# Halved low parts, a transposed dense load and reordered gram and layer-1 steps in a one-core DLRM tower

**Profile.** The page is one execution under the profiler, slowest core; times in us unless marked ns, Lnnn a source line. Parts: engine busy times, 40 slices in busy tenths (PEclk is TensorE's granted clock), DMA queues, the critical chain, the costliest instruction groups (busy, mean ns, idle before and its releaser), DMA issues.

```text
span 103.0 us, 2459 instructions
## 1 busy us (share of the span) xinstructions
PE 97.0 (94%) x1022; PEld 86.9 (84%) x1022; DVE 65.9 (64%) x105; ACT 41.8 (41%) x61; POOL 59.5 (58%) x63
## 2 busy tenths in 40 slices
PE   5799999999999999999999999699999899989991
PEld 5587888888888888888989999599999799978991
DVE  5699999999989999999960332572121533124131
ACT  0980623953972980970936232404222222100200
POOL 2777778778777777778777777777773000000000
PEclk9999999999999999999999999999999999999999
DMA  1999999949949938995111236764623002330000
GB/s 44 217 374 393 379 369 212 393 161 229 376 153 231 368 127 216 406 362 155 48 51 51 67 79 192 194 158 109 196 62 104 19 6 59 91 72 0 7 0 3
DMA packets 9152, 17.33 MB, mean 168 GB/s; under 512 B 4334, under 2 KB 4978, under 8 KB 9140
## 3 DMA queue, kind: packets, MB, share of 16 engines
q1 hardware_dynamic: 7058, 12.97, 39.2%
q0 software_dynamic: 1792, 3.67, 12.3%
q10 hardware_dynamic: 290, 0.53, 1.5%
HBM read 15.61 MB, written 1.55 MB: 167 GB/s over the span
## 4 chain that ended last, share of the span: by engine, by line
POOL 46%; PE 31%; issue 14%; DMA 5%; DVE 1%; ACT 1%; POOLq 0%
POOL vecs L315 46%; PE bank_ps L601 14%; PE bank_ps L618 7%; PE bank_ps L580 7%; DMA vecs<-tbl,idx 3%; PE bank_ps L559 2%; DMA idx<-ids 2%; PE bank_ps L629 1%; DVE h2T L416 1%; ACT XT L454 1%; DVE ids_y L421 0%; POOLq L135 0%
## 5 line engine op out<-in xcount | busy, mean ns | idle before, releaser
L315 POOL DMA_INDIRECT vecs<-tbl,idx x56 | 58.8, 1050 | 18.1 <-issue 16.5
L380 DVE TENSOR_SCALAR hot<-hot_id,row 128x1024 fp32r<-128x1024 int32 x40 | 27.2, 748 | 0.0
L454 ACT ACTIVATE XT<-bank_ps 128x512 f32<-128x512 f32 (+2 forms) x25 | 19.9, 913 | 16.2 <-PE bank_ps L559 16.2
L524 PE MATMUL bank_ps<-hot,high 128*128 128x512 f32 x80 | 26.3, 414 | 0.0
L524 PE MATMUL bank_ps<-hot,low 128*128 128x512 f32 x80 | 25.8, 408 | 0.0
L524 PEld LDWEIGHTS bank_ps<-hot,low 128*128 128x128 f32 x80 | 15.9, 198 | 3.5
L524 PEld LDWEIGHTS bank_ps<-hot,high 128*128 128x128 f32 x80 | 15.5, 200 | 3.3 <-DVE hot L391 0.3
L454 ACT ACTIVATE high<-raw 128x1024 fp32r<-128x1024 f32 (+1 forms) x14 | 12.7, 956 | 4.0 <-DMA raw<-hot_tables 4.0
L580 PE MATMUL bank_ps<-XT 128*54 128x54 f32 x512 | 13.4, 214 | 0.4 <-ACT XT L454 0.4
L580 PEld LDWEIGHTS bank_ps<-XT 128*54 128x54 f32 x512 | 13.1, 130 | 0.8 <-issue 0.7
L601 PE MATMUL bank_ps<-Z,w_sb 128*128 128x128 f32 x96 | 13.3, 275 | 0.0
(11 more groups left out here) (39 smaller groups left out, 67.4 us busy)
## 6 DMA issues: line engine op xcount, KB each, us to landing
raw<-hot_tables SPq DMA_DIRECT2D x10, 512.0 KB, 6.9
hot_id<-hot_ids SPq DMA_DIRECT2D x5, 512.0 KB, 4.6
scratch<-GT SPq DMA_DIRECT2D x16, 94.5 KB
vecs<-tbl,idx POOLq DMA_INDIRECT x56, 4.1
w_sb<-w SPq DMA_DIRECT2D x1, 768.0 KB, 7.4
Z<-scratch SPq DMA_DIRECT2D x16, 39.0 KB
raw<-hot_tables ACTq DMA_DIRECT2D x2, 256.0 KB, 4.0
raw<-hot_tables SPq DMA_DIRECT2D x2, 256.0 KB, 4.4
```

Of the source, the lines that this page charges most:

```text
L315: pool.indirect_dma_start(vecs[:, t % 2, slot - BASE, :], None, tables[f], bass.IndirectOffsetOnAxis(ap=idx[:, t, f:f + 1], axis=0),).then ...
L380: dve.tensor_scalar(hot[:, c, :, first * P:], hot_id[:, i % 2, :, first * P:], row[:, c:c + 1], None, ALU.is_equal).then_inc(hot_set, 1)
L454: return nc.scalar.activation(o, i, ACT.Copy)
L524: mm = nc.tensor.matmul(bank[PAIR_BANKS[i % 2][s]][:, first:, :].rearrange("p t b -> p (t b)"), part[:, i % 2, s, c, :], hot[:, c, s, firs ...
```

**Old kernel.**

| what | value |
|---|---|
| time, median of 3 runs | 104.88 us (104.8 to 105.05) |
| the profiled execution's own time, and its span | 104.76 us, 103.0 us |
| busy, TensorE / VectorE / ScalarE / GpSimd | 94% / 64% / 41% / 58% of the span |
| granted TensorE clock | 1.00 in every stretch |
| TensorE idle ahead of a turn of rows, released by a gather's DMA | 1.02 us, at 66.76 us |
| TensorE idle ahead of the second id row's spread, released by ScalarE (table load of 1.28 us ahead of it) | 0.65 us, at 4.30 us |
| GpSimd idle ahead of the first gather, released by the ids' DMA | 1.29 us, at 2.86 us |
| gathers on GpSimd | 56, 1.05 us each, 0.30 us between them |
| chain that ended last | GpSimd's gathers 46%, TensorE 31%, issue 14%, DMA 5% |

**Task.**

```python
all_vecs = jnp.concatenate([dense_proj[:, None, :], sparse_embs], axis=1)      # 512 x 27 x 128
interactions = jnp.einsum('bnd,bmd->bnm', all_vecs, all_vecs)
rows, cols = np.triu_indices(27, k=1)
z = jnp.concatenate([dense_proj, interactions[:, rows, cols]], axis=1)
h = jnp.concatenate([z, dense_proj], axis=1)                                    # 512 x 607
h = jnp.maximum(h @ W_top1 + b_top1, 0.0)                                       # 607 x 512
h = jnp.maximum(h @ W_top2 + b_top2, 0.0)                                       # 512 x 256
y = h @ W_top3                                                                  # 256 x 1
```

**Patch.** The low part of a pair is made in two halves of four chunks, with the second half behind the first four one-hot chunks. Both id rows are rounded on VectorE (the second was on ScalarE), and the last pad rows of Z are cleared on GpSimd. The dense vectors come transposed from the host in one load, straight into dT, and one ScalarE copy behind the second pair puts them into XT; TensorE transposes only gathered rows, in turns of 4, 4, 4 and 2. The second half of the last pair stands between the first and the second tile's grams, and the first turn of the last tile behind the third tile's grams. The last tile's dense passes of layer 1 (`lead`) are issued ahead of `three` of the tile before, into four PSUM banks. `two` of a late tile does not wait for the previous y; `three` does.

```diff
-WARM = (8, 8)
+WARM = (9, 8)
-BASE = 2 * sum(first == 0 for _, first in PAIRS)
+BASE = DENSE + 1
-def turns(t):
-    start = 2 * sum(t >= first for _, first in PAIRS)
-    return [range(b, min(b + 4, NVEC)) for b in range(start, NVEC, 4)]
+TURNS = [range(b, min(b + 4, NVEC)) for b in range(BASE, NVEC, 4)]
...
-        steps += [("pair", i, 0), ("high", i + 1), ("low", i + 1), ("hot", i + 1, 0), ("pair", i, 1), ("hot", i + 1, 1)]
-        steps += after_pair[i][:1] + [("pairout", i)] + after_pair[i][1:]
+        steps += [("pair", i, 0), ("high", i + 1), ("low", i + 1, 0), ("hot", i + 1, 0)]
+        steps += [("pair", i, 1), ("low", i + 1, 1), ("hot", i + 1, 1)]
+        steps += after_pair[i][:1] + [("pairout", i)] + after_pair[i][1:] + [("dense",)] * (i == 1)
...
-    steps += [("last", 0, range(CH))] + rows[2][:1] + [("lastout", 0)] + rows[2][1:2] + [("last", 1, range(HALF))]
-    steps += gram[0] + gram[1] + [("last", 1, range(HALF, CH))] + rows[2][2:] + [("lastout", 1), ("add",)] + rows[3][:1]
-    steps += gram[2] + one[0] + rows[3][1:2] + two[0] + one[1] + rows[3][2:] + three[0]
-    steps += gram[3] + two[1] + one[2] + three[1] + two[2] + three[2] + one[3] + two[3] + three[3]
+    steps += [("last", 0, range(CH))] + rows[2][:1] + [("lastout", 0), ("last", 1, range(HALF))] + rows[2][1:2]
+    steps += gram[0] + [("last", 1, range(HALF, CH))] + rows[2][2:] + [("lastout", 1), ("add",)]
+    steps += gram[1] + gram[2] + rows[3][:1] + one[0] + rows[3][1:2] + two[0]
+    steps += one[1][:-1] + rows[3][2:3] + one[1][-1:] + rows[3][3:] + three[0]
+    steps += gram[3] + two[1] + one[2] + three[1] + two[2] + [("lead", 3)] + three[2] + one[3] + two[3] + three[3]
...
+def h1_bank(t, u):
+    return (H1_BANKS + GRAM_BANKS)[u] if ("lead", t) in PROGRAM else H1_BANKS[u % 2]
...
             load_raw(2)
-            load_dense(0)
             load_raw(3)
-            load_dense(1)
             load_raw(4)
+            sp.dma_start(dT[:], dense).then_inc(dense_in, 16)
...
             save(0)
+            fetch(0)
             save(1)
-            fetch(0)
             fetch(1)
...
+            pool.wait_ge(ident_set, 2)
+            pool.memset(Z[96:128, :, :, KT - 1, :], 0.0).then_inc(pads_set, 1)
             pool.wait_ge(ids_in, 16)
...
-            def low_part(i):
+            def low_half(i, h):
+                part = slice(HALF * h, HALF * (h + 1))
                 for s in range(2):
                     n = 2 * i + s
-                    dve.wait_ge(high_set, part_done(n))
-                    dve.tensor_tensor(low[:, i % 2, s], raw[:, n % RAWS], high[:, i % 2, s].bitcast(F32),
+                    dve.wait_ge(high_set, high_done(n, h))
+                    dve.tensor_tensor(low[:, i % 2, s, part], raw[:, n % RAWS, part], high[:, i % 2, s, part].bitcast(F32),
                                       ALU.subtract).then_inc(low_set, 1)
...
-                dve.wait_ge(first_ids_in[0], 16)
-                dve.wait_ge(ids_cleared, 1)
-                copy(ids_r[0:1, 0, :], ids_i[0:1, :]).then_inc(ids_round[0], 1)
+                for s in range(2):
+                    dve.wait_ge(first_ids_in[s], 16)
+                    copy(ids_r[32 * s:32 * s + 1, s, :], ids_i[32 * s:32 * s + 1, :]).then_inc(ids_round, 1)
                 for n in GRAM_BANKS[1:]:
                     dve.memset(bank[n][:], 0.0).then_inc(gram_cleared, 1)
-                dve.memset(Z[96:128, :, :, KT - 1, :], 0.0).then_inc(pads_set, 1)
...
-                act.wait_ge(first_ids_in[1], 16)
-                act.wait_ge(ids_cleared, 1)
-                copy(ids_r[32:33, 1, :], ids_i[32:33, :]).then_inc(ids_round[1], 1)
...
+                if kind == "dense":
+                    act.wait_ge(dense_in, 16)
+                    copy(XT[:, :, :, DENSE].rearrange("p t (g j) -> p t j g", j=QUAD), dT[:]).then_inc(dense_set, 1)
...
+            def lead(t):
+                at = TILE_ORDER.index(t)
+                for u in range(UC):
+                    if u < 2:
+                        name, count = relu_done(TILE_ORDER[at - 1], u + 2)
+                        pe.wait_ge(h1_ready[name], count)
+                    else:
+                        name, count = evacuated(max(q for q in range(NK * TILES) if GRAM_BANKS[q % 3] == h1_bank(t, u)))
+                        pe.wait_ge(pulled[name], count)
+                    dense_part(t, u)
...
                     pe.wait_ge(h2_ready, VC * at)
-                    pe.wait_ge(y_ready, at)
+                    if not late(TILE_ORDER[at - 1]):
+                        pe.wait_ge(y_ready, at)
...
+                if n >= 1 and late(TILE_ORDER[n - 1]):
+                    pe.wait_ge(y_ready, n)
```

More of the change, by code:

```diff
@@ L72, in program @@
 def program():
-    rows = {t: [("rows", t, b) for b in range(len(turns(t)))] for t in range(TILES)}
+    rows = {t: [("rows", t, b) for b in range(len(TURNS))] for t in range(TILES)}
     after_pair = {0: rows[0][:1], 1: rows[0][1:3], 2: rows[0][3:] + rows[1][:1], 3: rows[1][1:2], 4: rows[1][2:]}
@@ L76, in program @@
     for i in range(NP - 1):
-        steps += [("pair", i, 0), ("high", i + 1), ("low", i + 1), ("hot", i + 1, 0), ("pair", i, 1), ("hot", i + 1, 1)]
-        steps += after_pair[i][:1] + [("pairout", i)] + after_pair[i][1:]
+        steps += [("pair", i, 0), ("high", i + 1), ("low", i + 1, 0), ("hot", i + 1, 0)]
+        steps += [("pair", i, 1), ("low", i + 1, 1), ("hot", i + 1, 1)]
+        steps += after_pair[i][:1] + [("pairout", i)] + after_pair[i][1:] + [("dense",)] * (i == 1)
     gram = {t: [("gram", t, k) for k in range(NK)] for t in range(TILES)}
-    one = {t: [("one", t)] for t in range(TILES)}
+    one = {t: [("one", t, u) for u in range(UC)] for t in range(TILES)}
     two = {t: [("two", t)] for t in range(TILES)}
     three = {t: [("three", t)] for t in range(TILES)}
-    steps += [("last", 0, range(CH))] + rows[2][:1] + [("lastout", 0)] + rows[2][1:2] + [("last", 1, range(HALF))]
-    steps += gram[0] + gram[1] + [("last", 1, range(HALF, CH))] + rows[2][2:] + [("lastout", 1), ("add",)] + rows[3][:1]
-    steps += gram[2] + one[0] + rows[3][1:2] + two[0] + one[1] + rows[3][2:] + three[0]
-    steps += gram[3] + two[1] + one[2] + three[1] + two[2] + three[2] + one[3] + two[3] + three[3]
+    steps += [("last", 0, range(CH))] + rows[2][:1] + [("lastout", 0), ("last", 1, range(HALF))] + rows[2][1:2]
[3 more added lines that the diff above has]
+    steps += gram[3] + two[1] + one[2] + three[1] + two[2] + [("lead", 3)] + three[2] + one[3] + two[3] + three[3]
     return steps
@@ L95, with high_done, low_done @@
 ROW_ENGINE = ["act" if PROGRAM.index(s) < OH_END or n % 2 else "dve" for n, s in enumerate(ROWS)]
-def part_done(n, half=1):
+def high_done(n, half=1):
     return 2 * half + n + 1 if n < 2 else n + 3
+def low_done(n, half=1):
+    return 4 * (n // 2) + 2 * half + n % 2 + 1
 def late(t):
@@ L173, in dlrm_tower @@
         ids_in = sem("ids_in")
-        dense_in = [sem(f"dense_in{t}") for t in range(TILES)]
+        dense_in = sem("dense_in")
         first_ids_in = [sem(f"first_ids_in{s}") for s in range(2)]
@@ L177, in dlrm_tower @@
         ids_cleared = sem("ids_cleared")
-        ids_round = [sem(f"ids_round{s}") for s in range(2)]
+        ids_round = sem("ids_round")
         ids_spread = sem("ids_spread")
@@ L187, in dlrm_tower @@
         w3_in = sem("w3_in")
-        gathered = [[sem(f"gathered{t}_{b}") for b in range(len(turns(t)))] for t in range(TILES)]
+        gathered = [[sem(f"gathered{t}_{b}") for b in range(len(TURNS))] for t in range(TILES)]
         ident_set = sem("ident_set")
@@ L231, in load_raw @@
                 if n >= RAWS:
-                    sp.wait_ge(low_set, part_done(n - RAWS))
+                    sp.wait_ge(low_set, low_done(n - RAWS))
                 sp.dma_start(raw[:, n % RAWS], hot_tables[n]).then_inc(raw_in[n % RAWS], 16)
[L235 to L238, removed]
             def save(t):
@@ L269, in _ @@
             sp.dma_start(w3_sb[:], w3).then_inc(w3_in, 16)
-            for t in range(2, TILES):
-                load_dense(t)
             sp.wait_ge(pads_set, 1)
@@ L304, in _ @@
                                base=0, pattern=[[-1, P]], channel_multiplier=1).then_inc(ident_set, 1)
+            pool.wait_ge(ident_set, 2)
+            pool.memset(Z[96:128, :, :, KT - 1, :], 0.0).then_inc(pads_set, 1)
             pool.wait_ge(ids_in, 16)
             for t in range(TILES):
-                for b, slots in enumerate(turns(t)):
+                for b, slots in enumerate(TURNS):
                     if t >= 2:
-                        before = max(n for n, s in enumerate(ROWS) if s[1] == t - 2
-                                     and set(turns(t - 2)[s[2]]) & set(slots))
-                        pool.wait_ge(turned, before + 1)
+                        pool.wait_ge(turned, ROWS.index(("rows", t - 2, b)) + 1)
                     for slot in slots:
[L313 to L318, removed]
+                        f = SLOT_VEC[slot] - 1
```

(72 more changed lines are left out.)

**Outcome.** The edit saved 1.1% of the run time.

| | before | after |
|---|---|---|
| time, median | 104.84 us (4 runs, 104.73 to 105.05) | 103.79 us (4 runs, 103.04 to 104.18) |
| ratio of times, 95% interval | | 0.9894 (0.987 to 0.9918) |
| the profiled execution's time, span | 104.76, 103.0 us | 104.18, 102.4 us |
| busy, TensorE / VectorE / ScalarE / GpSimd | 94 / 64 / 41 / 58% | 94 / 65 / 41 / 56% |
| last gather starts | 77.47 us | 74.21 us |

The kernel is 1.05 us faster, and the executions of the changed kernel lie further apart than those of before (1.14 against 0.32 us). Ratios leave out runs more than 1.5% above a kernel's fastest; where a kernel spreads further than that, the median of all its runs is told beside it.

What follows compares the result with a forecast made beforehand. It took the last gather's landing at about 80.4 us as the bound; 0.65 us at the grams' start plus 0.73 us in the tail made 1.4 us, 1.5 with a sooner landing: 103.4 us, between 102.3 and 104.5 us.

Steps and rivals of the forecast that it cites:

- The gathers keep their pace: GpSimd's 56 gathers keep number, start and pace; the last starts at 77.47 us and lands 2.89 us later, at about 80.4.
- What TensorE wins ahead of that turns into waits for gathers: Before 80.4 us, gains from id rows (0.65 us), four transposes (about 0.5) and the 1.0 us gather wait mostly become waits.
- The last grams start at 81.2 us: Behind the last landing, two transposes and a two-vector copy replace seven transposes, three vectors and a 0.36 us wait: 0.65 us gained.
- TensorE's lead of about a microsecond absorbs the halved low parts and the dense copy: In the pair stage, VectorE's extra 1.5 us over five pairs and one ScalarE dense copy were assumed to cost nothing.
- counter-case: VectorE sets the pair stage, losing 1.5 us plus 0.7 behind the dense copy: 105.4 us; chance of slower 0.11.
- what the prediction had the start and the transposes win: On TensorE ahead of the last landing: 0.65 us idle from the id rows, about 0.5 us from four dense transposes.
- The tail: At the end, the 0.51 us y wait moves behind a later product and dense passes fill 0.22 us for h2: 0.73 us.
- Dense passes ahead of Z bring no more: In the tail, issuing the last tile's dense passes ahead of Z gains nothing further, since Z was already in time.

**Why the prediction was right in its time and wrong in half of its reasons.**

It forecast 103.4 us in a range of 102.3 to 104.5 us, and 103.79 us was measured, 1.05 us below before where 1.4 to 1.5 us was forecast. The main cause of the gain is the tail: its two edits (layer 2 of a late tile no longer waits for the previous y, and the last tile's dense passes fill a wait for h2), put into the old kernel alone, brought 104.84 to 103.63 us, which is all of the measured gain. Ahead of the last grams the change won and lost about the same.

- *The gathers keep their pace, so the last lands at about 80.4 us and sets when the last grams start.* This step failed. The last gather started at 74.21 us instead of 77.47 us. A gather that began under one of VectorE's subtractions ended 0.82 us after that subtraction did, so whole ones of 1.21 us stretched three gathers to 1.97 us, and halves of 0.68 us hold one up for less. With whole ones put back into the changed kernel, the last gather started at 77.50 us again. The trace agrees with the Trainium skill, SBUF — State Buffer, section "Who interferes with whom": a VectorE instruction with two SBUF inputs contends with a GpSimd instruction that reads SBUF (a gather reads its row numbers from there). The same section tells of a probe in which `tensor_tensor`, the operation of these subtractions, did not stall a DMA; here it held gathers up by as much as 1.0 us, and the measurement decides.
- *What TensorE wins ahead of that turns into waits for gathers.* It turned into waits, but of another kind: 1.19 us for a one-hot chunk and 0.97 us for the second tile's Z, and none for a gather. Before, the grams' start did not move with TensorE (81.82, 81.84 and 81.86 us in three traces, whose first pairs ended up to 0.9 us apart); after, it is 80.79 us in one execution and 82.52 us in another, whose first pairs ended 1.2 us apart.
- *The last grams start at 81.2 us, a gain of 0.65 us.* With that floor gone, this term had no ground; the profiled execution lost 0.66 us there, and another won 1.07 us.
- *TensorE's lead of about a microsecond absorbs the halved low parts and the dense copy.* It did not. The halves were sized well (4 x 0.68 us a pair); the copy, which took 1.22 us, was given no size. Together they hit an engine without slack: VectorE set when the pair stage ended, as the prediction's own counter-case had it, though it cost some 1.2 us by medians where that case had 2.2. In one execution the copy held a high part back and VectorE waited 1.04 us for it; in another VectorE waited only 0.25 us and TensorE, itself earlier, still waited 1.19 us for a one-hot chunk. With the copy alone moved to where ScalarE is idle the kernel took 102.49 instead of 103.72 us. That is about what the prediction had the start and the transposes win; that it is this gain given back is a reading that no run shows.
- *The tail: 0.51 us for y and 0.22 us for h2.* Right in mechanism, too small in size: 1.22 us. Moving the wait for y alone shortened grams-to-end by 0.74 us, and the dense passes by a further 0.48 us. Each wait cost about 0.25 us more than the profile's idle time, in the matmuls behind it: on the chain 16 of them took 2.04 us behind the wait, 1.80 us without one; two of them 0.49 us behind a wait, where four in a row took 0.45 us. The Trainium skill says in TensorE: Matmul & The Clock Gate, section "Single matmul latency", that a lone bf16 matmul costs a constant beside its columns; these fp32 rows go the same way.
- *Dense passes ahead of Z bring no more, since Z was in time.* Held: the last tile's Z was not waited for before or after.

The total came out near partly by luck, because two errors offset each other: 0.5 us too little in the tail, and 0.65 us at the grams' start that did not come. The counter-case's sum, 2.2 - 1.6 us above 104.88 us, makes 105.5 us and not 105.4.

**What to carry to other kernels.**

A wait on the matmul engine's path can be worth more than its idle time, since the matmuls behind it take longer too: here 0.51 us of idle time was worth 0.74 us, and 0.22 us was worth 0.48 us. Before a gather queue is taken for a fixed floor, look at which gathers are long and what another engine ran under them. And before work is put on an engine with idle time, ask who waits for that engine's next result: ScalarE was busy 41% of the span, and moving one copy of 1.22 us to a better place took the kernel from 103.72 to 102.49 us.

**What the runs showed of the hardware that was not expected.**

- A gather issued by GpSimd that began while VectorE ran a subtraction of two SBUF operands ended 0.81 to 0.93 us after that subtraction, whole or half (71 gathers in eight traces). The 24 gathers of the changed kernel that began under a one-hot instruction, which reads one such operand beside a column of scalars, ended 0.81 to 0.82 us behind it, so these rows tie the hold-up to the time that the VectorE instruction has left and not to two operands alone. Under whole subtractions (1.21 us each) gathers took up to 1.97 us, under halves (0.68 us each) 0.96 us in most places and 1.41 us in one. In the changed kernel, gathers that began while VectorE was idle took 0.94 to 0.95 us.
- TensorE's 512-column matmuls went from 0.43 to 0.23 us, start to start, at a point that differed between executions, from about 8.8 us in one to about 11.7 us in another, with much the same work ahead of it, while the granted clock of the stretch read 1.00. The kernel before hid this behind its gathers (104.68 to 105.07 us over all its runs); in the changed kernel it moves the time: it makes 1.2 us between two executions that lie 1.73 us apart (102.45 and 104.18 us).
